# Depthwise 3x3 sign convolution: loads of 120 rows instead of 128

## The diff under test

`LOAD_ROWS`, the number of rows that a load brings for every image but the last, goes from 128 to 120. Stores, compute, waits and the order of all instructions stay.

```diff
     TC = TAPS * C
-    LOAD_ROWS = FULL
+    LOAD_ROWS = FULL - 8
```

## The computation

```python
def _gn(v, G=32, eps=1e-5):
    B_, H_, W_, C_ = v.shape
    g = v.reshape(B_, H_, W_, G, C_ // G)
    m = jnp.mean(g, axis=(1, 2, 4), keepdims=True)
    s = jnp.var(g, axis=(1, 2, 4), keepdims=True)
    return ((g - m) / jnp.sqrt(s + eps)).reshape(v.shape)

# x: (16, 112, 112, 256) float32; kernel: (3, 3, 256, 1) float32
# ste_sign(v) = +1 where v >= 0, -1 elsewhere
def _L0_conv_ref(x, kernel):
    xq = ste_sign(x)
    kq = ste_sign(kernel)
    rhs = kq.reshape(3, 3, 1, 256)
    return jax.lax.conv_general_dilated(xq, rhs, window_strides=(1, 1), padding='SAME',
        feature_group_count=256, dimension_numbers=('NHWC', 'HWIO', 'NHWC'))

out = x + _L0_conv_ref(_gn(x), kernel)
```

## The kernel as it stood

| | |
|---|---|
| time, median of 3 runs | 1412.95 us (1405.2 to 1416.4) |
| profiled execution, its own time | 1413.65 us |
| span of that execution | 1411.6 us |
| VectorE busy | 1060.5 us (75%) |
| TensorE matmul busy | 980.4 us (69%) |
| GpSimd busy | 693.5 us (49%) |
| ScalarE busy | 589.4 us (42%) |
| DMA, SyncE's queue | 121884 packets, 439.66 MB, 84.4% of 16 engines' span |
| loads, 420 of 512.0 KB | 7.2 us from issue to landing (median) |
| loads, 28 of 448.0 KB | 7.3 us |
| stores, 448 of 448.0 KB | 7.5 us |

### Its profile

How to read it: one execution, slowest core, us unless ns; L and a number is a source line. 1 busy time by engine, 2 the same in 40 slices (tenths; PEclk the granted TensorE clock), 3 DMA queues, 4 the chain that set the end, 5 groups by cost and what they waited for, 6 DMA issues and landing times.

```text
span 1411.6 us, 58138 instructions
## 1 busy us (share of the span) xinstructions
PE 980.4 (69%) x25276; PEld 907.5 (64%) x25276; DVE 1060.5 (75%) x1033; ACT 589.4 (42%) x2081; POOL 693.5 (49%) x549
## 2 busy tenths in 40 slices
PE   0376876777587676767767687676867667687872
PEld 0375866667577575766757577575867657586772
DVE  4296895959779596885959769596896959689593
ACT  0961435534255551435535155551535545144500
POOL 2763555525455352655515455352555525355460
PEclk9997797969879797996979879798797989878696
DMA  8929899797997969899697996969889796998846
GB/s 249 406 92 386 319 336 356 267 375 278 380 367 246 388 253 378 310 358 365 223 381 280 368 378 243 385 239 390 325 325 367 281 391 266 384 319 287 265 155 213
DMA packets 122241, 443.72 MB, mean 314 GB/s; under 512 B 14488, under 2 KB 14488, under 8 KB 121992
## 3 DMA queue, kind: packets, MB, share of 16 engines
q1 hardware_dynamic: 121884, 439.66, 84.4%
q10 hardware_dynamic: 108, 0.29, 0.2%
HBM read 234.37 MB, written 205.52 MB: 312 GB/s over the span
## 4 chain that ended last, share of the span: by engine, by line
DMA 24%; PE 22%; SPq 19%; DVE 16%; issue 12%; ACT 5%; DVEq 0%; ACTq 0%
DMA out_dram<-slots 15%; PE conv L342 15%; SPq L153 11%; DMA slots<-x_dram 8%; DVE flags L428 8%; SPq L148 8%; DVE slots L437 8%; ACT slots L274 5%; PE averages L315 4%; PE averages L372 2%; SPq L179 1%; DVE bands L392 0%; SPq L167 0%; DVEq L434 0%; DVEq L61 0%
## 5 line engine op out<-in xcount | busy, mean ns | idle before, releaser
L342 PE MATMUL conv<-flags,bands 124*128 124x56 fp8e4 (+1 forms) x24576 | 851.7, 197 | 255.8 <-issue 156.6
L250 POOL TENSOR_TENSOR bands<-pattern,word_mask 124x672 int32<-124x672 int32 x528 | 685.8, 1336 | 683.0 <-PE conv L342 658.3
L342 PEld LDWEIGHTS conv<-flags,bands 124*128 124x128 fp8e4 x24576 | 818.1, 103 | 288.2 <-issue 284.9
L274 ACT ACTIVATE slots<-slots 112x448 f32<-112x448 f32 x1024 | 573.8, 564 | 712.1 <-DMA slots<-x_dram 686.0
L428 DVE TENSOR_TENSOR flags<-slots,averages 112x912 fp8e4<-112x912 f32 x512 | 561.1, 1097 | 229.4 <-PE averages L315 229.2
L437 DVE TENSOR_TENSOR slots<-slots,conv 112x896 f32<-112x896 f32 x512 | 552.4, 1080 | 80.2 <-PE conv L342 78.8
L274 ACT ACTIVATION_READ_ACCUMULATOR slots<-slots 112x1 f32 x1024 | 193.1, 189 | 0.0
L315 PEld LDWEIGHTS averages<-sums,averager 112*112 112x112 f32 x640 | 104.0, 231 | 88.6 <-issue 76.3
L315 PE MATMUL averages<-sums,averager 112*112 112x2 f32 (+2 forms) x640 | 109.8, 276 | 70.3 <-ACT slots L274 70.2
L372 PE MATMUL averages<-averager 112*112 112x512 f32 x60 | 58.2, 1105 | 80.9 <-DMA slots<-x_dram 80.9
L372 PEld LDWEIGHTS averages<-averager 112*112 112x112 f32 x60 | 14.3, 285 | 103.0 <-DMA slots<-x_dram 101.3
(11 more groups left out here) (17 smaller groups left out, 2.8 us busy)
## 6 DMA issues: line engine op xcount, KB each, us to landing
slots<-x_dram SPq DMA_DIRECT2D x420, 512.0 KB, 7.2
out_dram<-slots SPq DMA_DIRECT2D x448, 448.0 KB, 7.5
slots<-x_dram SPq DMA_DIRECT2D x28, 448.0 KB, 7.3
bands<-kern_dram SPq DMA_DIRECT2D x6, 126.0 KB
bands<-kern_dram ACTq DMA_DIRECT2D x3, 96.0 KB
bands<-kern_dram SPq DMA_DIRECT2D x2, 84.0 KB
bands<-kern_dram SPq DMA_DIRECT2D x2, 42.0 KB
```

Source lines behind the costliest of these rows:

```text
L250: nc.gpsimd.tensor_tensor(dst, src, msk, ALU.mult).then_inc(bands_ready, 1)
L274: nc.scalar.activation(here, here, ACT.Copy, accum_out=sums[:, side, g:g + 1]).then_inc(sums_ready, 1)
L342: product = nc.tensor.matmul(sums_to[:, lo:hi], bands[:, at:at + FULL], moving[:, lo + off:hi + off], start=dw == 1, stop=dw == 2)
```

## Measured

The edit cost 4.6% of the run time.

| | before | 120 rows |
|---|---|---|
| time, median of 4 runs beside each other | 1414.7 us | 1480.7 us (1472.9 to 1482.2) |
| ratio, with its 95% interval | 1 | 1.0458 (1.0398 to 1.0517) |
| span of the profiled execution | 1411.6 us | 1479.5 us |
| DMA, SyncE's queue: packets, MB, share | 121884, 439.66, 84.4% | 118104, 425.89, 83.3% |

The account below looks back on a forecast made before the run. The prediction took the kernel to be bound by transfers where the change acts. To 1413 us it added 38 us for bare turns and 9 us for the first loads: 1460 us, range 1400 to 1555.

Parts of the forecast that it names:

- The reason given: All loads but the last image's: 120 rows run at the slower 112-row pace, 1.52 us a load instead of 1.33.
- the turns: Bare turn of 14 stores and 14 loads in each image: 2.7 us longer each, 38 us over 14 turns.
- the fill: First 42 loads in a row before the first turn: 0.22 us more each, 9 us, most of it waited for.
- the compute in between: The other turn of each image runs under compute, at 0.80 busy, with room for the 2.7 us.
- general price of 0.19 us a row: Fullest engine's rows at the 112-row pace: 1.33 us over seven rows, so eight rows cost 1.52 us a load.

## Review

### Why the prediction was right, and which of its terms were off

**The direction and the size of the whole.** 1460 us was forecast and 1480.7 measured, within the range of 1400 to 1555. The reason given held in the main: transfers that do not bring 128 rows at once run slower per row, and this outweighs the bytes saved. Where the time is lost was forecast wrongly: most of it was put into the turns of stores and loads, and about half of it or more came from the loads that run alone at the start. That the sum came near is in part luck.

**Main cause.** A transfer of 120 rows is slower than one of 128. Alone, 120-row loads move 219 GB/s where 128-row loads move 405, 2.24 us each instead of 1.29; the packets of 4,096 bytes take 287 ns instead of 165. With only the first 42 loads, which run alone, at 120 rows the kernel lost 34 us of the 65. What slows them is how a transfer deals its rows to the engines: other possible causes were tried singly. Read from unbroken DRAM, 120-row loads still moved 223 GB/s, so the places of the rows in DRAM are not it. With 105 rows (fifteen shares of seven) they moved 268 GB/s, the same as 112 rows on sixteen shares, so the engine that is left out is not it. And with all 128 rows loaded into all 128 partitions, but as two transfers of 64 rows, they moved 231 GB/s and the kernel took 1515.8 us. Bytes, rows and partitions are the same there; the dealing differs, and the number of transfers. The small packets that end a transfer took only 17 ns each, so their number does not explain it. That the packets hold each other up at SBUF is argued below and not shown.

That a 120-row load is served by fifteen engines shows in the packets: it has 3,780 fewer than before over 420 loads (121,884 - 118,104), nine a load, which are eight rows and one small completion packet; the packets under 512 B fell by 420, one a load. By this the trace agrees with the Trainium skill, DMA: Bandwidth & Descriptors, "Why a DMA increments its semaphore by 16 and not by 1", where the engines are the largest number up to 16 that divides the slowest dimension.

Where the packets wait, and on what, is told by no trace here. The Trainium skill, SBUF — State Buffer, "Door 1: The DMA port swizzle", states that partitions reach memory through 16 ports, by the bits of the partition number, and that a transfer to partitions 0 to 63 reaches only 8 of them, for about 218 GB/s when it is long; the run with two transfers of 64 rows measured 231 GB/s, 6% above that. The Trainium skill, DMA: Bandwidth & Descriptors, "The descriptor swizzle", states that in a 128-partition transfer each engine writes one port of its own. My reading, argued and not shown: if a 120-row transfer gives each engine eight neighbouring rows in sequence, engines that keep step reach the same eight ports at any moment, which fits 219 GB/s; with seven neighbouring rows each they spread over more ports, which fits the 268 GB/s of 112 and 105 rows.

**Step that missed, the fill.** The prediction added 9 us for the first 42 loads, from a price of 1.52 us a load. The loads alone took 2.24 us. The first comparison came 25.1 us later and the first store 31.7 us later. Before, the second side of the first image had landed at 56.0 us, just as ScalarE's sums of the first side ended (55.6 us), so nothing hid slower loads. With only the first 42 loads at 120 rows the kernel lost 34 us (26 to 42); with only these back at 128 rows the loss shrank from 65 to 21 us. So the fill carries about 34 to 44 us of 65: by these middle values more than half of the loss sits in 42 of 448 loads. The error came from pricing a load that runs alone by loads that ran among stores.

**Step that missed, the turns.** Each turn of 14 stores and 14 loads whose end the next image waits for (from an image's first store to the landing of the last load) was to be 2.7 us longer. The fifteen became 16.7 us longer in all, 1.1 us each. From 100 to 1250 us a packet took 161.7 ns against 154.8. On the fullest engine a pair is 17 packets (seven rows and eight rows, with one small packet each), so 17 x 6.9 ns = 0.12 us a pair was the extra, not 0.19. Over half of what is left sits where the loads run alone again, behind the turn's last store: in the turns of images 1 to 14 the time from the landing of the last store to that of the last load was 8.1 us on average instead of 7.5, with 207 ns instead of 180 for a packet of 4,096 bytes, and the time up to the last store's landing 34.2 us instead of 33.8, with 182 ns instead of 179. Why so little of the half rate remains beside stores was not tried.

**Step that missed, the compute in between.** The other turn of each image, under compute, was said to cost nothing. But the left halves (from an image's first comparison to its first store) became 28.0 us longer, 6.6 us in the first image and about 1.5 us in each later one. This stretch is VectorE's, and what it waited for more was TensorE, as the waits over the whole span show (engine, line and what it waited for, us in total, times, longest). With 120 rows:

```profile
DVE flags L428 <- PE averages L315: 281.8, 84, 50.8
DVE slots L437 <- PE conv L342: 94.8, 73, 4.0
```

Before:

```profile
DVE flags L428 <- PE averages L315: 229.2, 75, 25.1
DVE slots L437 <- PE conv L342: 78.8, 71, 4.6
```

The first of these holds the fill's 25 us too. In the first image TensorE's clock tells the difference. These are its left halves, before and with 120 rows (window, length, busy times of the engines, granted clock, DMA share, GB/s):

```profile
58.50:95.63 37.13, 31.14 (x881) 30.01 (x882) 34.52 (x35) 27.09 (x97) 22.12 (x18) 1.00 0.36 140
```

```profile
83.56:127.30 43.74, 34.21 (x882) 33.31 (x882) 34.77 (x35) 27.08 (x97) 22.23 (x18) 0.88 0.54 126
```

With 120 rows the clock was at its lower level, 1.2 GHz, for 10.2 us of it, and VectorE's waits of 3.8 and 2.9 us for TensorE's averages end at 100.0 and 107.0 us, inside the two low stretches (95.7 to 102.5 and 105.9 to 109.3 us). In the runs whose first 42 loads were of 128 rows this half took 37.0 and 37.1 us with no low clock; in those whose first loads had 120 rows or came as two of 64 it took 43.4 to 44.5 us, with 6.8 to 10.2 us of it. So these 6.6 us belong to the slow fill.

The later left halves are less clear. Those of images 1 to 14 had the clock at 1.2 GHz for 17.0 us each instead of 14.6, by the clock's own record in the trace. In the stretch from 783 to 827 us the granted clock was 0.74; the like stretch before, 729 to 772 us, had 0.83. While the last load was awaited, just ahead of these stretches, TensorE was busy 6.1 of 14 us, and before 3.2 of 13 us: more, and not less. The clock goes some of the way, but it was not isolated: with the first 42 loads at 128 rows and the rest at 120 it was low for 14.6 us a left half, as before, and the left halves were still 1.1 us longer. The size itself is uncertain: with 120 rows read from unbroken DRAM the later left halves were only 0.7 us longer each, and with two transfers of 64 rows they were no longer than before (40.9 against 41.2 us), though the loads were slower. What lengthens them stays open.

**Errors that offset.** 9 us for the fill against 25 to the first comparison, 38 us for the turns against 17, nothing for the left halves against 28. The measured terms make 70 us, the last image took 1.9 us less, and the two spans differ by 68 us. The sum, 47 forecast and 66 measured by the medians, was nearer than its terms.

**A reading that was too bold.** In the kernel before, the last image's 112-row loads, among stores, cost per pair what 128-row loads cost, and from this the prediction took a general price of 0.19 us a row (a load's 1.33 us over seven rows). With 112 rows in every load the kernel took 1461.1 us, ratio 1.0311. Its fifteen turns were only 1.1 us longer in all, as that reading says, but loads alone ran at 268 GB/s, and the left halves held 23.8 us more. One load type sampled in one stretch did not give its price in the others.

### What to carry to other kernels

A transfer that writes rows nobody needs can be the cheaper one: judge a load by the microseconds that it takes, not by its bytes, and with rows of 4,096 bytes as here, keep all 128 partitions in one transfer where the layout allows it. Price a transfer in each setting in which it runs, alone and among stores, since a 120-row load cost 2.24 us against 1.29 in the one and about 0.12 us more per pair in the other. Look first at stretches where the queue runs without company, as the fill at the start: there a change of shape shows undiluted.

### What the runs showed that I had not expected

- Loads alone, by shape: 128 rows in one transfer 405 GB/s, 112 rows 268, 105 rows 268, two transfers of 64 rows 231, 120 rows 219. 120 rows were slower than 112.
- Fifteen engines with seven rows each moved as much as sixteen (268 GB/s); the packets were shorter, 207 ns against 220. The DMA engines' busy share near 1 did not mean that they moved what they can: at a like share the 128-row loads moved 405 GB/s. What they waited on is not shown.
- The half rate of loads alone became a 4.5% longer packet where stores ran between them, and part of that came from the few loads behind each turn's last store.
